# Cross attention's last batch in three parts over two queues, the mixture's input loaded ahead, and self attention's sums and constants moved earlier

## Chip, cores and metric

One core of a Trainium2 chip runs the whole program, six stages of a transformer block pair, in one launch. The metric is the device time of that launch in microseconds (us); lower is better. The program is written by hand for each engine: TensorE (PE, matmuls), VectorE (DVE), ScalarE (ACT), GpSimd (POOL) and SyncE (SP, which issues most DMAs). Engines meet only at semaphores; within one engine the order of the program text is the order of execution. ACT and POOL have DMA queues of their own besides SP's.

## The reference

The input x has 8 batches of 256 tokens of 512 features, 2048 tokens in all. Six sublayers follow each other, each behind a layer norm and added to x:

```python
x = x + _L0_attn_ref(_layernorm(x, axis=-1), ...)      # gated linear recurrence
x = x + _L0_xattn_ref(_layernorm(x, axis=-1), ctx_2048, mask, mask, ...)   # cross attention
x = x + _L0_ffn_ref(_layernorm(x, axis=-1), ...)       # mixture of 8 experts, 2 per token
x = x + _L1_attn_ref(_layernorm(x, axis=-1), ...)      # causal self attention, 16 heads
x = x + _L1_xattn_ref(_layernorm(x, axis=-1), ctx_2048, ctx_2048)          # attention over channels
x = x + _L1_ffn_ref(_layernorm(x, axis=-1), ...)       # 16 experts, 2 per token, and a shared one
```

The change touches the second, third and fourth. Cross attention has 16 heads of 16 channels (of the 256 rows of a batch) and 512 positions; the mixture takes the two best experts of each token by a router and adds their outputs with the router's weights; self attention works on 256 sequences of eight tokens, with a bias on queries, keys, values and the dense layer.

## The kernel before, in words

**Cross attention** (`cross_attend`) works through 8 batches (B) of 4 groups of 4 heads. For each group PE forms scores twice (once for the row maxima on DVE, once for the exponentials on ACT) and the products with the values; the value matrix has an extra column, so that a row with the sums of the exponentials comes out too. ACT copies each group's result to `total` (`read_out`, L1051). Division and residual are done a batch at a time and one batch late: SP spreads the rows of sums over partitions (`spread_sums`, L852, four DMAs), DVE inverts them (L1011, L1013), SP stores the inverses to DRAM (L858) and loads them back as broadcasts (L863, four DMAs), POOL multiplies and adds x (L1111, L1117), and SP stores x (`store_x`, L845, four DMAs of 16 partitions each). For the last batch all of this stands behind the loop, and DVE does the product and the sum (L1033, L1036). All of SP's part is in one program order, among the loads of the coming groups.

**The mixture** (`moe`) then loads all of x into SBUF, token 16p + g in partition p, as eight DMAs of two tokens a partition (L1833, L1837), with the identity, the router's weights and constants in between and behind on the same queue. One batch of cross attention is 256 tokens, thus 16 partitions. DVE takes statistics (`statistics`, L2117) and normalizes (L2129) in lots of four tiles, PE transposes (L1910) and forms the router's scores, DVE ranks them. SP then loads the weights of three experts (`load_expert`), and through `prefetch` the four weight matrices of self attention (L1152), and stores empty rows (L1871). Tokens are gathered by expert, 128 to a tile. For each tile PE forms gate and up (L2002), transposes the next tile (L1992) and forms the down product (L2010); DVE multiplies gate and up (L2249) and copies the result into one of two buffers (L2255); SP stores it to `y_rows` (L1883). The handshake on these buffers is:

```python
with sp.Fori(first, end) as n:
    sp.wait_ge(scattered, 16 * n + 1)      # L1881: every store before has landed
    sp.sem_inc(y_free, 1)
    sp.wait_ge(y_done, n + 2)
    sp.dma_start(by_slot[0][bass.ds(n * P, P)], y[:, ...]).then_inc(scattered, 16)
```

DVE copies result n once `y_free` is n + 1, and PE forms the down product of tile n once result n - 1 is copied. After the last tile of expert e, SP loads expert e + 3 into the buffers that e has left.

**Self attention** (`self_attend`) first loads six constants on SP (L1230, L1231), among them one that broadcasts rows of 128 bytes. It runs 16 steps of 128 tokens. For each token POOL gathers the two rows of the mixture (`gather`, L1446); DVE adds them to x with their weights (L1352), takes statistics (L1356, L1359), POOL forms the power -1/2 (`power`, L1438), DVE normalizes (L1361): all of this is `normalize(n + 2)`, called in step n after the context is divided (L1408) and ahead of the bias on the next values. PE's order in a step is: scores (L1272), query and key of step n + 1 (L1253), context (L1285), values of n + 1 (L1259), transposes of the context (L1294), transposes of xn of n + 2 (L1243), the dense product (L1302), which waits for ACT's copy of the transposed context (L1335). POOL adds the dense bias (L1464) after xn is read.

## Time and profile before

| | us |
|---|---|
| median of 3 runs (2007.1 to 2011.79) | 2008.52 |
| profiled execution | 2010.97 |
| its span, first to last instruction | 2009.2 |
| PE busy | 1757.9 |
| DVE busy | 975.6 |
| ACT busy | 650.4 |
| POOL busy | 458.9 |

The page lists busy times by engine, groups of instructions by line, and DMAs. The timeline gives start and duration of instructions, with the idle time of the engine ahead of them and what ended it in brackets; instructions of one kind that follow each other are merged into one row. SPq is SP's queue: such a row is the time to issue DMAs, not to move them. The list of waits sums idle time by what it waited for. The table by stretches gives, for each stretch of time, busy time of each engine, the clock granted to PE as a share of 2.4 GHz, the mean busy share of the 16 DMA engines and the GB/s that they moved.

### The profile page before, as it was taken

The numbers are of one execution on the slowest core, as the hardware profiler recorded it, in microseconds if no ns is written. First come the engines' busy times: TensorE is split into PE (matmuls) and PEld (weight loads), VectorE is DVE, ScalarE is ACT, GpSimd is POOL, SyncE is SP. The second block draws the span as 40 slices with busy tenths as digits, with TensorE's granted clock in tenths as the row PEclk, the third lists the DMA queues.
The fourth block names the chain that finished last, engine by engine and source line by source line (L and its number), as shares of the span: only waits on it lengthen the run. The fifth ranks groups of instructions, "written<-read, shape, count | busy, mean of one in ns | idle before, by whom it ended". The sixth has DMA issues, their size and how long they took to land. (4 is left out here: it accounts for less than half of the span.)

```text
span 2009.2 us, 38201 instructions
## 1 busy us (share of the span) xinstructions
PE 1757.9 (87%) x13196; PEld 1093.2 (54%) x13196; DVE 975.6 (49%) x1878; ACT 650.4 (32%) x1181; POOL 458.9 (23%) x566
## 2 busy tenths in 40 slices
PE   6994958999999914999969999978979999999987
PEld 5882431222222213888856766743444458888866
DVE  5566977888888444222225555536654211111111
ACT  3561432777777812322211111102221012222211
POOL 1001224244444411410012122100011112332332
PEclk9996986999999956999979999989989999999989
DMA  3013899588885349643121111004251036485652
GB/s 128 11 42 144 291 289 156 95 133 130 132 132 91 43 144 328 206 152 107 45 76 41 38 47 38 31 22 153 93 195 51 21 116 188 106 237 149 170 117 37
DMA packets 141471, 237.29 MB, mean 118 GB/s; under 512 B 24096, under 2 KB 70104, under 8 KB 140752
## 3 DMA queue, kind: packets, MB, share of 16 engines
q1 hardware_dynamic: 103216, 167.49, 32.0%
q0 software_dynamic: 18784, 43.40, 9.6%
q10 hardware_dynamic: 19392, 25.43, 3.6%
q8 instruction: 40, 0.66, 0.1%
q14 instruction: 39, 0.32, 0.1%
HBM read 166.04 MB, written 69.57 MB: 117 GB/s over the span
## 5 line engine op out<-in xcount | busy, mean ns | idle before, releaser
L2002 PEld LDWEIGHTS moe_gu_ps<-moe_xsT,moe_wgu 128*128 128x128 f32 (+1 forms) x3104 | 359.2, 188 | 44.6 <-issue 43.3
L2002 PE MATMUL moe_gu_ps<-moe_xsT,moe_wgu 128*128 128x128 f32 (+1 forms) x3104 | 362.3, 276 | 4.5 <-issue 3.8
L1006 DVE TENSOR_REDUCE xatt_neg_max<-xatt_s_ps 128x1 f32<-128x512 f32 x512 | 318.6, 684 | 57.7 <-PE xatt_s_ps L932 57.3
L1065 ACT ACTIVATE xatt_probs<-xatt_s_ps 128x1024 f32<-128x1024 f32 x256 | 250.9, 1020 | 94.3 <-PE xatt_s_ps L949 94.2
L2249 DVE TENSOR_TENSOR moe_act_t<-moe_gate,moe_gu_ps 128x128 f32<-128x128 f32 (+1 forms) x194 | 55.4, 287 | 284.6 <-ACT moe_gate L2077 284.6
L2010 PE MATMUL moe_y_ps<-moe_wd,moe_act_t 128*128 128x512 f32 (+1 forms) x388 | 182.4, 601 | 6.6 <-DVE moe_act_t L2249 6.6
L2077 ACT ACTIVATE moe_gate<-moe_gu_ps 128x128 f32<-128x128 f32 (+1 forms) x194 | 53.6, 276 | 390.1 <-PE moe_gu_ps L2002 390.0
L2300 POOL DMA_INDIRECT moe_ring<-moe_xn,moe_slot_token x92 | 88.7, 965 | 184.6 <-ACT moe_xs L2066 52.6
L932 PE MATMUL xatt_s_ps<-xatt_k,xatt_q 102*128 102x512 bf16 x320 | 110.1, 386 | 1.4 <-DVE xatt_neg_max L1006 0.6
L2010 PEld LDWEIGHTS moe_y_ps<-moe_wd,moe_act_t 128*128 128x128 f32 (+1 forms) x388 | 68.6, 193 | 64.1 <-issue 38.9
L932 PE MATMUL xatt_s_ps<-stacks_k,stacks_q 102*128 102x512 bf16 x192 | 76.3, 440 | 27.4 <-DMA xatt_ident<-in_ident 24.9
L949 PE MATMUL xatt_s_ps<-xatt_q,xatt_k 105*128 105x512 bf16 x320 | 94.6, 379 | 0.8 <-ACT xatt_probs L1065 0.2
L2313 POOL DMA_INDIRECT out<-moe_y,moe_slot_row x32 | 50.8, 1587 | 176.3 <-DVE moe_y L2257 97.8
L2257 DVE TENSOR_SCALAR moe_y<-moe_y_ps,moe_slot_weight 128x512 f32 x40 | 30.0, 751 | 120.0 <-PE moe_y_ps L2010 100.5
L1952 PE MATMUL moe_gu_ps<-moe_ring,moe_wgu 128*128 128x512 f32 (+1 forms) x192 | 85.6, 606 | 1.2 <-ACTq L2051 1.2
L941 PE MATMUL xatt_out_ps<-xatt_probs,xatt_v 128*32 128x512 f32 x640 | 85.2, 604 | 0.7 <-ACT xatt_probs L1065 0.7
L932 PEld LDWEIGHTS xatt_s_ps<-xatt_k,xatt_q 102*128 102x128 bf16 x320 | 24.9, 97 | 97.4 <-DVE xatt_neg_max L1006 63.9
L1550 PE MATMUL cattn_s_ps<-cattn_xn,cattn_src 128*128 128x512 f32 x128 | 57.8, 607 | 12.2 <-DVE cattn_xn L1592 12.2
L1910 PE MATMUL moe_y_ps<-moe_ident,moe_ring 128*128 128x128 f32 x128 | 23.0, 340 | 50.6 <-DMA moe_rw<-in_moe_router 39.6
L932 PEld LDWEIGHTS xatt_s_ps<-stacks_k,stacks_q 102*128 102x128 bf16 x192 | 15.9, 99 | 93.3 <-DVE xatt_neg_max L1006 50.6
L1253 PE MATMUL sattn_q_ps<-sattn_xT,attn_wq 128*128 128x128 f32 x512 | 64.2, 286 | 0.9 <-ACT sattn_xT L1326 0.9
L1446 POOL DMA_INDIRECT sattn_result<-y_rows,attn_pos x32 | 33.9, 1061 | 134.2 <-POOLq L53 126.3
(267 smaller groups left out, 2658.0 us busy)
## 6 DMA issues: line engine op xcount, KB each, us to landing
moe_wd<-in_moe_w_down SPq DMA_DIRECT2D x24, 512.0 KB, 7.4
moe_wgu<-in_moe_w_gate SPq DMA_DIRECT2D x16, 704.0 KB, 4.8
moe_wgu<-in_moe_w_up SPq DMA_DIRECT2D x16, 704.0 KB, 6.7
y_rows<-moe_y SPq DMA_DIRECT2D x37, 256.0 KB, 2.2
v_aug<-xproj_v_out SPq DMA_DIRECT2D x8, 1024.0 KB, 5.1
moe_xn<-moe_ring ACTq DMA_DIRECT2D x8, 1024.0 KB, 7.0
k_parts<-xproj_part ACTq DMA_DIRECT2D x16, 384.0 KB, 6.4
q_parts<-xproj_part ACTq DMA_DIRECT2D x16, 384.0 KB, 3.6
```

What stands on the lines that cost most here:

```text
L932: nc.tensor.matmul(s1_ps[:, s1_bank(g, job)], q[slot][0:MAX_ROW, h, t * P:(t + 1) * P], k[slot][0:MAX_ROW, h, :], start=True, stop=True).t ...
L941: mm = nc.tensor.matmul(out_ps[at, :], v[slot][:, t, at], probs[:, 2 * (t % 2) + h // 2, h % 2], start=(t == 0), stop=(t == S_TILES - 1), ...
L949: mm = nc.tensor.matmul(s2_ps[:, pair, r], k[slot][0:DEPTH, h, t * P:(t + 1) * P], q[slot][:, h, :], start=True, stop=True)
L1006: nc.vector.tensor_reduce(neg_max[g % 2][:, j:j + 1], s1_ps[:, bank], AX.X, ALU.max, negate=True).then_inc(max_done, 1)
L1065: nc.scalar.activation(probs[:, u % 4], s2_ps[:, u % 2], ACT.Exp).then_inc(exp_done, 1)
L1253: mm = nc.tensor.matmul(out[:, m * P:(m + 1) * P], w[:, c, m * P:(m + 1) * P], xT[s][:, c], start=(c == 0), stop=(c == DC - 1))
L1550: mm = nc.tensor.matmul(s_ps[:, e], src[s][:, c, e * P:(e + 1) * P], xn[s][:, c], start=(c == 0), stop=(c == CC - 1))
L1952: mm = nc.tensor.matmul(gu_ps[0:size, 2 * (m % 2) + g], sgu[:, g, c, at:at + size], xT[:, c, b * BLK:(b + 1) * BLK], start=(c == 0), stop= ...
L2002: mm = nc.tensor.matmul(gu_ps[0:size, m, g * P:(g + 1) * P], wgu[s][:, g, c, at:at + size], xsT[:, c], start=(c == 0), stop=(c == DC - 1))
L2010: mm = nc.tensor.matmul(y_ps[:, 0], act_t[0:size, m], wd[s][0:size, m], start=(m == 0), stop=(m == FT - 1))
L2249: nc.vector.tensor_tensor(act_t[0:size, m], gate[0:size, m], gu_ps[0:size, m, P:2 * P], ALU.mult).then_inc(act_done, 1)
L2300: pool.indirect_dma_start(ring[:, at:at + D], None, xn_rows[:, :], bass.IndirectOffsetOnAxis(ap=slot_token[:, n:n + 1], axis=0)).then_inc( ...
```

## The change

Cross attention: the last batch (B - 1) goes through division and residual in three parts, groups 0 and 1, group 2, and group 3, each with a tile for its sums, semaphores of its own and its own slot in `inverses`. Parts 0 and 1 are begun on SP during the last batch; of part 2, SP issues the DMAs of two heads and ACT those of the other two. DVE inverts part 0 and finishes it, inverts 1 and 2, finishes 1 and 2.

The x of the mixture is a tile that exists during cross attention already, and is loaded from there (`next_rows`): partitions 0 to 79 in batch 6 between two of SP's other steps, 80 to 95 after the store of batch 5, and 96 to 127 in two DMAs once the last stores have landed. The mixture's eight loads are gone; its first statistic, and the store of the empty rows, wait for all four loads.

`prefetch` moves from ahead of the store of the empty rows to behind the results of expert 0 and ahead of the load of expert 3, and takes the six constants of self attention with it.

In self attention `normalize` is split: sums and statistics are `prepare`, which is called for the tile after, n + 3, behind the bias on the values; what is left of `normalize` stands where it stood. POOL adds the dense bias ahead of the power and gathers of the next tile, five tiles ahead in place of four.

```diff
@@ cross_attend
+        PARTS_AT = ((0, 2), (2, 3), (3, 4))
+        den_part = [st.sb(f"den_part{i}", [P, GROUP * GROUPS * D // P]) for i in range(len(PARTS_AT))]
...
+        def spread_part(eng, i, heads=range(GROUP)):
+            g0, g1 = PARTS_AT[i]
+            eng.wait_ge(den_set, len(PARTS_AT))
+            eng.wait_ge(out_read, 1 + GROUPS * (B - 1) + g1)
+            rows = ROW_TILE // GROUPS
+            for h in heads:
+                row = ROW_TILE * h + HD
+                eng.dma_start(den_part[i][ROW_TILE * h + rows * g0:ROW_TILE * h + rows * g1],
+                              total[1][row:row + 1, g0:g1].rearrange("p g (j c) -> p (g j) c", j=rows)).then_inc(part_sums[i], 16)
+        def store_part_inverses(eng, i):
+            eng.wait_ge(last_inv, i + 1)
+            eng.dma_start(inverses[B - 1 + i].rearrange("h (j c) -> (h j) c", j=ROW_TILE), den_part[i][:]).then_inc(part_stored[i], 16)
+        def load_part_inverses(eng, i, heads=range(GROUP)):
+            g0, g1 = PARTS_AT[i]
+            eng.wait_ge(part_stored[i], 16)
+            eng.wait_ge(ratio_done, B)
+            eng.sem_inc(parts_seen[i], 1)
+            for h in heads:
+                eng.dma_start(inv[ROW_TILE * h:ROW_TILE * h + HD, g0:g1],
+                              inverses[B - 1 + i, h:h + 1, g0 * D:g1 * D].to_broadcast([HD, (g1 - g0) * D]).rearrange(
+                                  "p (g t) -> p g t", g=g1 - g0)).then_inc(part_inv[i], 16)
+        def store_part(eng, i, heads=range(GROUP)):
+            g0, g1 = PARTS_AT[i]
+            eng.wait_ge(part_x[i], 1)
+            for h in heads:
+                eng.dma_start(out_view[B - 1, h][:, g0:g1],
+                              x[1][ROW_TILE * h:ROW_TILE * h + HD, g0:g1]).then_inc(part_out[i], 16)
+        def next_rows(eng, p0, p1, r0=0, r1=16):
+            eng.dma_start(x_next[p0:p1, r0:r1],
+                          x_out[16 * p0:16 * p1].rearrange("(p r) t -> p r t", r=16)[:, r0:r1]).then_inc(x_here, 16)
...
+                        if known and b == B - 2 and g == 1:
+                            next_rows(sp, 0, 16 * (B - 3))
                         if g == 0:
                             spread_sums(b - 1, 1 - s)
                         if g == 1:
                             spread_inverses(b - 1)
+                    if known and b == B - 1:
+                        spread_part(sp, 0)
+                        store_part_inverses(sp, 0)
+                        load_part_inverses(sp, 0)
+                        spread_part(sp, 1)
                     if not first:
                         store_x(b - 1, 1 - s)
...
+                            if known and b == B - 2:
+                                next_rows(sp, 16 * (B - 3), 16 * (B - 2))
                             load_x(b + 1, 1 - s)
...
-                spread_sums(B - 1, 1)
-                spread_inverses(B - 1)
-                store_x(B - 1, 1)
+                store_part_inverses(sp, 1)
+                spread_part(sp, 2, range(GROUP // 2))
+                load_part_inverses(sp, 1)
+                store_part(sp, 0)
+                load_part_inverses(sp, 2, range(GROUP // 2))
+                store_part(sp, 1)
+                store_part(sp, 2, range(GROUP // 2))
...
+                for i in range(len(PARTS_AT)):
+                    sp.wait_ge(part_out[i], 16 * GROUP)
+                sp.sem_inc(sp_seen, 1)
+                for r in (0, 8):
+                    next_rows(sp, 16 * (B - 2), P, r, r + 8)
...
+                invert_part(0)
+                finish_part(0)
+                invert_part(1)
+                invert_part(2)
+                finish_part(1)
+                finish_part(2)
...
+                late = range(GROUP // 2, GROUP)
+                spread_part(act, 2, late)
+                store_part_inverses(act, 2)
+                load_part_inverses(act, 2, late)
+                store_part(act, 2, late)
@@ SelfAttendWeights.load
+        for dst, src in zip(self.sb, self.drams):
+            sp.dma_start(dst[:], src.rearrange("(c p) e -> p c e", p=P)).then_inc(self.loaded, 16)
+        for dst, src in self.others:
+            sp.dma_start(dst[:], src).then_inc(self.loaded, 16)
@@ self_attend
                     if more:
                         bias_v(n + 1, 1 - s)
+                    if not isinstance(n, int) or n + 3 < STEPS:
+                        prepare(n + 3, 1 - s)
                     dve.wait_ge(based, n + 1)
                     dve.wait_ge(d_full, n + 1)
...
-                for n in range(FIRST):
-                    normalize(n, n)
-                dve.wait_ge(loaded, 16 * LOADS)
+                prepare(0, 0)
+                normalize(0, 0)
+                prepare(1, 1)
+                normalize(1, 1)
+                dve.wait_ge(weights.loaded, weights.count)
...
                 bias_v(0, 0)
-                lookahead_pairs(dve, STEPS, step, 2)
+                prepare(2, 0)
+                lookahead_pairs(dve, STEPS, step, 4)
...
                 for n in range(STEPS):
-                    if n + FIRST < STEPS:
-                        power(n + FIRST, n % 2)
-                    if n + 4 < STEPS:
-                        gather(n + 4)
                     pool.wait_ge(xn_done, n + 1)
                     pool.sem_inc(xn_seen, 1)
                     nc.gpsimd.tensor_tensor(tile(n), tile(n), bd[:], ALU.add).then_inc(based, 1)
+                    if n + 3 < STEPS:
+                        power(n + 3, (n + 1) % 2)
+                    if n + 5 < STEPS:
+                        gather(n + 5)
@@ moe
-                if prefetch is not None:
-                    prefetch(sp)
                 if by_slot is not None:
-                    for i in range((A - CERTAIN + 1) // 2):
-                        sp.wait_ge(x_in_tiles[i], 16)
+                    sp.wait_ge(*x_here)
...
+                        if e == 0:
+                            prefetch(sp)
                         if e + WSLOTS < E:
                             load_expert(e + WSLOTS)
...
-                        if x_in is not None and n % 2 == 0:
-                            dve.wait_ge(x_in_tiles[n // 2], 16)
+                        if x_here is not None and n == 0:
+                            dve.wait_ge(*x_here)
+                            dve.sem_inc(stats_seen, 1)
```

## Rows read from the trace of the kernel before

**Rows 1.** The page's part 1: busy time, share, instructions, by engine.

```profile
PE 1757.9 (87%) x13196; PEld 1093.2 (54%) x13196; DVE 975.6 (49%) x1878; ACT 650.4 (32%) x1181; POOL 458.9 (23%) x566
```

**Rows 2.** Timeline of all engines, hand-over to the mixture: start, us, engine, line.

```profile
707.60 2.42 SPq L852 DMA_DIRECT2D xatt_den<-xatt_total  x4
711.31 0.55 DVE L1011 RECIPROCAL xatt_den<-xatt_den 128x64 f32<-128x64 f32 x1 [29.85 <-DMA xatt_den<-xatt_total]
...
712.15 0.36 SPq L858 DMA_DIRECT2D inverses<-xatt_den  x1
713.72 1.73 SPq L863 DMA_DIRECT2D xatt_inv<-inverses  x4
720.01 2.50 DVE L1033 TENSOR_TENSOR xatt_total<-xatt_total,xatt_inv 128x512 f32<-128x512 f32 x4 [7.88 <-DMA xatt_inv<-inverses]
...
724.94 2.67 SPq L845 DMA_DIRECT2D x<-xatt_x  x4
732.16 0.36 SPq L1833 DMA_DIRECT2D attn_x<-x  x1
...
735.75 1.28 DVE L2117 BATCH_NORM_STATS2 moe_stats<-attn_x 128x6 f32<-128x512 f32 x2 [2.79 <-DMA attn_x<-x]
...
742.10 1.88 DVE L2129 TENSOR_SCALAR moe_ring<-attn_x,moe_mean_var,moe_rstd 128x512 f32<-128x512 f32 x4
...
746.48 5.24 PE L1910 MATMUL moe_y_ps<-moe_ident,moe_ring 128*128 128x128 f32 x24 [39.57 <-DMA moe_rw<-in_moe_router]
...
767.91 0.29 DVE L2148 TENSOR_REDUCE moe_most<-moe_r_ps 128x16 f32<-128x128 f32 x1 [9.24 <-PE moe_r_ps L1929]
```

**Rows 3.** Timeline of PE and SP in the first mixture's experts.

```profile
798.09 5.70 PE L2002 MATMUL moe_gu_ps<-moe_xsT,moe_wgu 128*128 128x128 f32 x32 [0.69 <-ACT moe_xsT L2070]
...
830.94 0.40 SPq L1811 DMA_DIRECT2D moe_wgu<-in_moe_w_gate  x1
...
835.13 3.73 PE L2002 MATMUL moe_gu_ps<-moe_xsT,moe_wgu 128*128 128x128 f32 x32
...
836.56 0.37 SPq L1883 DMA_DIRECT2D y_rows<-moe_y  x1
...
850.59 1.88 PE L2010 MATMUL moe_y_ps<-moe_wd,moe_act_t 128*128 128x512 f32 x4
```

**Rows 4.** Waits of PE in self attention's steps: us in all, times, longest.

```profile
PE sattn_xT_ps L1243 <- DVE sattn_xn L1361: 15.4, 14, 1.9
```

**Rows 5.** Line 845, cross attention's stores of x: from issue to landing.

```profile
DMA to landing us min/median/max: 2.9/3.5/4.3
```

**Rows 6.** Table by stretches: busy times, granted clock, DMA share, GB/s.

```profile
727.00:728.00 1.00, 0.00 (x0) 0.00 (x0) 0.00 (x0) 0.00 (x0) 0.00 (x0) 0.50 0.96 107
728.00:729.00 1.00, 0.00 (x0) 0.00 (x0) 0.00 (x0) 0.00 (x0) 0.00 (x0) 0.50 0.96 178
796.00:800.00 4.00, 3.03 (x13) 2.63 (x14) 0.00 (x0) 1.34 (x3) 1.08 (x2) 0.50 1.03 412
...
836.00:838.00 2.00, 2.00 (x20) 2.00 (x19) 0.51 (x2) 0.28 (x1) 0.45 (x1) 1.00 1.06 384
```

**Rows 7.** DMA issues, us to landing: stores of results, all, then 828 to 842.

```profile
y_rows<-moe_y SPq DMA_DIRECT2D x37, 256.0 KB, 2.2
...
y_rows<-moe_y SPq DMA_DIRECT2D x2, 256.0 KB, 4.3
```

**Rows 8.** Timeline of POOL and DVE at the start of self attention.

```profile
1022.38 0.95 POOL L1446 DMA_INDIRECT sattn_result<-y_rows,attn_pos  x1 [0.30 <-issue]
...
1029.17 0.75 DVE L1352 SCALAR_TENSOR_TENSOR attn_x<-sattn_result,attn_pos_weights,attn_x 128x512 f32<-128x512 f32 x1 [2.37 <-DMA sattn_result<-y_rows,attn_pos]
```

**Rows 9.** Line 1446, the gathers of self attention: from issue to landing.

```profile
DMA to landing us min/median/max: 3.3/3.6/6.8
```

**Rows 10.** Timeline of PE in step 14, which normalizes no later tile.

```profile
1325.15 3.70 PE L1259 MATMUL sattn_v_ps<-attn_wv,sattn_xT 128*128 128x512 f32 x8
1328.69 0.60 PE L1294 MATMUL sattn_k_ps<-sattn_ident,sattn_ctx 128*128 128x128 f32 x4
1330.16 3.70 PE L1302 MATMUL sattn_q_ps<-attn_wd,sattn_ctxT 128*128 128x512 f32 x8 [0.88 <-ACT sattn_ctxT L1335]
```

More of the change, by code:

```diff
@@ L819, in cross_attend @@
         out_view = x_out.rearrange("(b g h d) t -> b h d g t", g=GROUPS, h=GROUP, d=HD)
+        parts_seen = [st.sem(f"parts_seen{i}") for i in range(3)]
         def by_batch(eng, body, pairs):
@@ L1021, in batch @@
                             inverse(b - 1)
+                for i in range(len(PARTS_AT)):
+                    nc.vector.memset(den_part[i][:], 1.0).then_inc(den_set, 1)
                 for m in range(AHEAD):
@@ L1305, in _ @@
                 pe.wait_ge(weights.loaded, weights.count)
-                pe.wait_ge(loaded, 16 * LOADS)
                 transpose_x(0, 0)
@@ L1452, in _ @@
                 pool.wait_ge(consts, 2)
-                for n in range(FIRST):
-                    power(n, n)
+                for n in range(FIRST + 1):
+                    power(n, n % 2)
                     gather(n + 2)
-                pool.wait_ge(loaded, 16 * LOADS)
+                pool.wait_ge(weights.loaded, weights.count)
                 for n in range(STEPS):
-                    if n + FIRST < STEPS:
-                        power(n + FIRST, n % 2)
-                    if n + 4 < STEPS:
-                        gather(n + 4)
                     pool.wait_ge(xn_done, n + 1)
@@ L1661, in chunked, with moe @@
     return [(at, min(P, f - at)) for at in range(0, f, P)]
-def moe(nc, name, order, x, x_in, router_w, bias, w_gate, w_up, w_down, shared, consts, xn_rows, rows, prefetch=None, by_slot=None):
+def moe(nc, name, order, x, x_here, router_w, bias, w_gate, w_up, w_down, shared, consts, xn_rows, rows, prefetch=None, by_slot=None):
     E, _, F = w_gate.shape
@@ L2382, in build @@
     with Stage(nc, "attn") as st:
-        weights = SelfAttendWeights(st, *(a[f"attn_{n}"] for n in ("wq", "wk", "wv", "wd")))
         x3 = st.sb("x", [P, NT * D])
+        x3_here = st.sem("x_here")
+        with Stage(nc, "stacks") as ss:
+            stacks = Stacks(ss, range(3))
+            cross_project(nc, x1, a["ctx"], a["mask"], a["mask_cols"], a["xattn_wq"], a["xattn_bq"], a["xattn_wk"], a["xattn_bk"],
+                          a["xattn_wv"], a["xattn_bv"], q_parts, k_parts, q_mask, k_mask, v_aug, stacks)
+            cross_attend(nc, x1, a["mask_den"], q_parts, k_parts, q_mask, k_mask, v_aug, stacks, inverses, a["ident"], x2,
+                         x3[:].rearrange("p (r t) -> p r t", r=NT), x3_here)
+        weights = SelfAttendWeights(st, *(a[f"attn_{n}"] for n in ("wq", "wk", "wv", "wd", "bqk", "bv", "bd", "seen", "other")),
+                                    a["ident"])
         pos = st.sb("pos", [P, TOP, NT], I32)
```

102 lines of the change are left out of this document (49 added, 53 removed).

## The prediction, made before the changed kernel was run

> **What bounds the kernel now.** I read the page first: TensorE (PE) is busy 87% of the span [rows 1], so time is to be had where PE stands still or runs at the lower clock. Then three stretches that the diff touches, in order of time, by the timeline. The hand-over from cross attention to the first mixture [rows 2]: from the first issue of the last row sums at 707.60 to PE's first matmul of the router at 746.48 PE does nothing. The reader sees a chain in which one thing runs at a time: four issues of sums, DVE's reciprocal, a store of the inverses, four loads of them, DVE's multiply and add, four stores of x, the stage's end, x loaded anew, statistics, and PE, released not by x but by the router's weights, which SP queued behind all eight loads of x. Next the experts [rows 3]: PE goes from tile to tile without a gap, SP loads the next expert's weights at 830.94 and stores a result per tile. Last, self attention: the list of waits shows PE idle 15.4 us in 14 of 16 steps for xn of the tile after next [rows 4].
>
> **The hand-over.** Before, the last store of x starts near 726.95 (724.94 and three of the four issues of 2.67 [rows 2]) and lands 3.5 later [rows 5], at 730.45. After, only the last of the four groups goes through the whole chain, in two queues of two issues each. Sums: 0.6 an issue, the last starts at 708.2 in place of 709.4; landing as before 1.9 later (711.31 less 709.4), 710.1. Reciprocal and product 0.84 (711.31 to 712.15), store of inverses 1.57 (712.15 to 713.72): 712.5. Here ACT's queue is free, but SP still has part one's loads (1.73) and part zero's stores (2.67) to issue. They begin when part one's inverses are back, which I estimate at 709.4, behind the stores of batch 6; so SP's two last loads start at 713.8 and 714.25, 1.3 late. Their landing: 5.0 today after the last issue (720.01 less 715.0) for four times the bytes; I take 2.7 (716.9), nearer to the 2.9 that is the least in [rows 5]. DVE a quarter of 4.93: 718.2. Two stores a queue: the last starts at 718.9 and lands, a quarter of the bytes, in an estimated 2.4: 721.3, 9.2 earlier. Ends: 5.8 earlier if the loads still take 5.0 and the stores 3.5, 10.5 earlier if SP isn't late.
>
> Then x. Rows 0 to 95 of the partitions are loaded during batches 6 and 7, 3.1 MB of DMA. That pushes back the inverses of batches 5 and 6 on SP by up to some 9 us (2.6 MB at the 384 GB/s of a full load to the 107 of 16 partitions [rows 6] is 7 to 24 us of moving); what depends on them is GpSimd's division and the residual, which nothing but later stores wait for, so I put it at nothing; were that cover gone, placing the maxima for batch 7 would be late by the same few microseconds. The last 32 partitions, 1.05 MB in two DMAs, are issued at 721.4, and the statistics wait for all of it. 0.52 MB to 128 partitions took 3.6 (732.16 to 735.75), of it 1.4 at 384 GB/s, so 2.2 is fixed. No row shows 32 neighbouring partitions. 16 partitions move at 107 GB/s, two such groups at once at 178 [rows 6]; I take 178 as the nearest: 5.9 and 2.2, x here at 729.5; at 107 it would be 733.3, at 384 726.2. The statistics start 6.3 earlier (ends, with those of the chain: 10.7 earlier, 1 later).
>
> The Trainium skill, "SBUF — State Buffer", Door 1: the DMA port swizzle, says that bandwidth follows the ports that the partitions reach, four for 16 neighbours (104 GB/s measured) and eight for 32 (189 GB/s); the trace agrees for 16 with 107. By its 189 the load would take 0.3 less, an estimate from that page.
>
> PE gains more than DVE. First normalized tile: 742.10 and 0.47, that is 6.8 after the first statistic; now the router's weights are loaded with nothing large behind which to queue, so PE starts at 736.3 in place of 746.48, 10.2 earlier. From there to DVE's first look at the logits it needs 21.4 (767.91 less 746.48). Before, PE had a stock of normalized tiles; after, it follows DVE, and I take off an estimated 0.7 for tiles not there yet. Term: -9.5, ends -3 and -14.
>
> **Self attention's weights and constants move.** The four weight loads leave the stretch after the routing, where nothing waited for them: 0 gained. They and six loads of constants now stand on SP between the results of expert 0 and the weights of expert 3. Counted: 4.19 MB of weights, 0.87 of constants, 1.57 of expert 3, 6.6 MB ahead of the next result's store on the same queue. Who waits: SP tells DVE that a result buffer is free only when the store before has landed. There are two buffers. Take 830.94 [rows 3] as zero: the store of tile 5 comes behind the backlog, the copy of tile 7 needs it landed, and PE's product of tile 8, due at 850.59, needs that copy. So there is cover of 18.9. Price: 6.6, the store and an estimated five gathers that run besides (0.26 MB each) make 8.2 MB, at 384 GB/s 21.4; with 2.2 fixed, and an estimated 1.4 for first issue and the constants' 128-byte pieces, the store lands at 25. Then 0.8 for the copy: 25.8 less 19.65 is 6.2 of idle PE. After a long idle stretch the granted clock is 0.50, 1.2 GHz [rows 6], and the first tile's up and gate products take 5.70 in place of 3.73 [rows 3]; product, transposes and the rest of about 5.7 us at half rate cost an estimated 2.8. Term: +9.0. Ends: 0 (the backlog fits the cover), and +15 at 300 GB/s. I take 384 since that row is a load of an expert beside gathers.
>
> A load ahead on the same queue does hold the store: its landing is 4.3 around 830.94 and 2.2 over all [rows 7]. The Trainium skill, "DMA: Bandwidth & Descriptors", Queues, rings and completion order, speaks against the new place: each engine consumes a queue's descriptors in ring order. The trace agrees (4.3 against 2.2). By that rule the hold stands as computed; without it the sum is that of rival one.
>
> **The start of self attention.** The six loads of constants are gone there. The second gather, issued at 1022.38, was summed at 1029.17 [rows 8], 6.8 later, where the median gather lands in 3.6 [rows 9]; the sum would start at 1026.1. Term: -3.1, ends -1.5 and -3.5. New there is the third tile's sum and statistics ahead of the first softmax on DVE, an estimated 3 us, hidden behind PE's products of query and key for step 1.
>
> **The steps.** Sums, statistics and GpSimd's power of the tile after next now come a step earlier, so DVE normalizes right after the context. PE then waits for ACT's copy of the context instead: in step 14, which has no xn, that wait is 0.88 from transposes to product [rows 10]. Four transposes of xn fit in it, 0.5 (the four of 1328.69 are modelled at 0.60, overlapping). 0.38 is left: 15.4 [rows 4] less 14 times 0.38 is 10.1. The moved work on DVE, some 3 us, lies beside PE's product of 3.70 [rows 10]; without that cover the gain would go back step by step. The bias add on GpSimd moves beside DVE's softmax; nothing there is short of time. Term: -10.1, ends -7 and -12.
>
> **Sum.** -9.5 + 9.0 - 3.1 - 10.1 = -13.7. The profiled execution took 2010.97 (span 2009.2), so 1997.3; the median of the three runs is 2008.52, 2.45 below it, so 1994.8.
>
> **Rivals.** One: the backlog fits the cover of 18.9 (faster drain, or SP's store overtaking). For it: DMA has run at 412 GB/s [rows 6]; against: even at that 8.2 MB take 19.9, more than the cover before anything fixed. 1994.8 less 9.0 is 1985.8. Two: the steps keep their length, because another wait, DVE late for the last add or gathers late, takes the place of xn. For it: DVE's own list gets longer between value bias and add; against: PE works 3.70 there. 1994.8 and 10.1: 2004.9. Three, slower: the same hold on the results' store, but the backlog drains at 178 GB/s as the hand-over's stores did [rows 6]. Landing then at 49.7 (8.2 MB in 46.1, and 3.6), idle 30.9, with the clock 33.7, against gains of 22.7: 2019.5. It decides from a landing at 38.8, a drain under 233 GB/s. Against: weight loads to 128 partitions in the same phase show 384.
>
> **How the numbers follow.** Forecast 0.58, rival one 0.22, two 0.12, three 0.08. A measurement of this kernel can tell about 0.2%, 4 us. Rival two lies on that bound, half of it no change. Faster 0.84, the same 0.08, slower 0.08. The range takes in rival one with the long end of the hand-over's gain, and rival two: 1983 to 2005.
>
> **What would show it.** First statistic near 729.5 and PE's router near 736; a PE gap of about 6 in the first mixture some 19 us after expert 0's last store, with a store of a result landing after 20 us or more; a second sum of self attention some 3.7 after its gather's issue in place of 6.8; waits of PE for xn gone, those for the context's copy at 0.3 to 0.4 in 14 steps. Wrong if there is no such gap, if the last 32 partitions come as slowly as 16 do, or if PE still waits a microsecond a step before the transposes of xn.

## The result, and the profile after

The changed kernel takes 2003.14 us (median of 11 runs), the kernel before beside it 2009.26 (11 runs). The ratio is 0.9966 (95% interval 0.9958 to 0.9975), 6.8 us less, where 13.7 less was forecast. The profiled execution took 2004.9 with a span of 2003.1, 6.1 below the span before; where these 6.1 come from is read here at eight points of the program that both traces have. The page's first part answers [rows 1]:

```profile
PE 1766.4 (88%) x13196; PEld 1097.2 (55%) x13196; DVE 978.2 (49%) x1885; ACT 649.6 (32%) x1181; POOL 457.0 (23%) x566
```

Points of the kernel before that the earlier rows lack, from the timelines of ACT, PE and DVE (start, us, engine, line): the last read-out of cross attention, the first tile of expert 0, the last result of the first mixture, the first and the last scores of self attention.

```profile
706.98 0.60 ACT L1051 ACTIVATE xatt_total<-xatt_out_ps 128x512 f32<-128x512 f32 x1 [1.19 <-PE xatt_out_ps L941]
796.28 1.12 PE L1992 MATMUL moe_t_ps<-moe_ident,moe_xs 128*128 128x128 f32 x4 [9.15 <-ACT moe_xs L2066]
1016.21 0.69 DVE L2255 COPY moe_y<-moe_y_ps 128x512 f32 x1 [1.75 <-PE moe_y_ps L2010]
1048.92 1.29 PE L1272 MATMUL sattn_s_ps<-sattn_k,sattn_q 32*32 32x32 f32 x128
1333.80 1.29 PE L1272 MATMUL sattn_s_ps<-sattn_k,sattn_q 32*32 32x32 f32 x128
```

The same points, with those that answer to [rows 2, 3, 8], in the timelines of the changed kernel:

```profile
705.39 0.60 ACT L1132 ACTIVATE xatt_total<-xatt_out_ps 128x512 f32<-128x512 f32 x1 [1.19 <-PE xatt_out_ps L1005]
720.27 0.79 SPq L875 DMA_DIRECT2D attn_x<-x  x2
728.42 2.47 DVE L2204 BATCH_NORM_STATS2 moe_stats<-attn_x 128x6 f32<-128x512 f32 x4 [4.93 <-DMA attn_x<-x]
734.65 3.80 PE L1996 MATMUL moe_y_ps<-moe_ident,moe_ring 128*128 128x128 f32 x16 [29.33 <-DVE moe_ring L2216]
759.29 0.29 DVE L2235 TENSOR_REDUCE moe_most<-moe_r_ps 128x16 f32<-128x128 f32 x1 [11.57 <-PE moe_r_ps L2015]
783.80 1.11 PE L2078 MATMUL moe_t_ps<-moe_ident,moe_xs 128*128 128x128 f32 x4 [5.29 <-ACT moe_xs L2152]
785.60 6.58 PE L2088 MATMUL moe_gu_ps<-moe_xsT,moe_wgu 128*128 128x128 f32 x32 [0.69 <-ACT moe_xsT L2156]
...
1018.08 0.69 DVE L2342 COPY moe_y<-moe_y_ps 128x512 f32 x1 [1.75 <-PE moe_y_ps L2096]
1024.19 0.95 POOL L1540 DMA_INDIRECT sattn_result<-y_rows,attn_pos  x1 [0.30 <-issue]
1027.73 0.75 DVE L1439 SCALAR_TENSOR_TENSOR attn_x<-sattn_result,attn_pos_weights,attn_x 128x512 f32<-128x512 f32 x1 [0.73 <-DMA sattn_result<-y_rows,attn_pos]
1046.35 1.29 PE L1359 MATMUL sattn_s_ps<-sattn_k,sattn_q 32*32 32x32 f32 x128
1328.46 1.29 PE L1359 MATMUL sattn_s_ps<-sattn_k,sattn_q 32*32 32x32 f32 x128
```

Each start after, less that before, and the step from one point to the next:

| point | after less before | of the stretch | forecast |
|---|---|---|---|
| last read-out of cross attention | -1.6 | -1.6 | 0 |
| look at the logits | -8.6 | -7.0 | -9.5 |
| first tile's transposes | -12.5 | -3.9 | 0 |
| expert 0 over (first issue behind it on SP) | -11.6 | +0.9 | 0 |
| last result of the mixture | +1.9 | +13.5 | +9.0 |
| first scores of self attention | -2.6 | -4.4 | -3.1 |
| last scores | -5.3 | -2.8 | -10.1 |
| end of the span | -6.1 | -0.8 | 0 |

The -1.6 of the first row stands already at 225 us, in a stage that the change doesn't touch (227.23 before, 225.65 after, for the same products), so it is the difference of two executions. Two terms carry most of the miss: the mixture is held longer, and the steps of self attention hardly get shorter. A gain of 3.9 that had been put at nothing makes up a third of it.

**The hold.** SP's queue, DVE and PE of the changed kernel around the loads of self attention's weights (timelines; in the brackets, the idle time before and what ended it):

```profile
819.34 0.40 SPq L1247 DMA_DIRECT2D attn_wq<-in_attn_wq  x1
...
821.92 3.75 SPq L1247 DMA_DIRECT2D attn_wd<-in_attn_wd  x1
825.71 3.21 SPq L1249 DMA_DIRECT2D attn_ident<-in_ident  x1
...
832.25 0.44 SPq L1249 DMA_DIRECT2D attn_kept<-in_attn_other  x1
832.73 7.37 SPq L1903 DMA_DIRECT2D moe_wgu<-in_moe_w_gate  x1
...
843.23 0.69 DVE L2342 COPY moe_y<-moe_y_ps 128x512 f32 x1 [15.30 <-SPq L1965]
843.43 12.64 SPq L1967 DMA_DIRECT2D y_rows<-moe_y  x4
...
844.17 3.78 PE L2096 MATMUL moe_y_ps<-moe_wd,moe_act_t 128*128 128x512 f32 x4 [10.71 <-DVE moe_act_t L2336]
847.74 4.53 PE L2088 MATMUL moe_gu_ps<-moe_xsT,moe_wgu 128*128 128x128 f32 x32
```

SP's issues, 0.40 for the first, stood for 3.75, 3.21 and 7.37 us. So SP didn't come round to its next result before 843, and the copy of tile 6, which needs SP to have come round, waited 15.3 us for SP itself, not for a store to land. Behind it PE stood 10.7 us and then ran its next products in 3.78 and 4.53, in place of 1.88 and 3.73 [rows 3].

**The steps.** The waits of PE in self attention (us in all, times, longest):

```profile
PE sattn_xT_ps L1330 <- DVE sattn_xn L1450: 13.5, 1, 13.5
PE sattn_q_ps L1389 <- ACT sattn_ctxT L1421: 7.9, 16, 0.9
```

The 14 waits for xn of [rows 4] are gone but for the stage's start, those for the context's copy are 0.44 in 14 steps. By these waits the steps would be some 9 us shorter. But the scores themselves, 1.29 in every step before, now take 1.82 in steps 1 to 11. Step 2 in the timeline of POOL and PE, before (first fence) and after (second):

```profile
1083.87 0.95 POOL L1446 DMA_INDIRECT sattn_result<-y_rows,attn_pos  x1 [0.30 <-issue]
...
1086.77 1.29 PE L1272 MATMUL sattn_s_ps<-sattn_k,sattn_q 32*32 32x32 f32 x128
```

```profile
1083.35 1.00 POOL L1540 DMA_INDIRECT sattn_result<-y_rows,attn_pos  x1 [0.19 <-issue]
1083.72 1.82 PE L1359 MATMUL sattn_s_ps<-sattn_k,sattn_q 32*32 32x32 f32 x128
1084.65 0.95 POOL L1540 DMA_INDIRECT sattn_result<-y_rows,attn_pos  x1 [0.30 <-issue]
```

Before, both gathers were done 1.95 ahead of the scores; after, the second one starts beside them. That is a suspicion; the runs below test it.

### The profile page after: what moved, and what is told of

Read it like the earlier page. It is cut to its first block and busy times, and to the rows that moved or that the text cites. A ratio compares the mean times of both kernels' runs of the same rounds, so it can differ in the third digit from the quotient of the medians.

```text
span 2003.1 us, 38234 instructions
## 1 busy us (share of the span) xinstructions
PE 1766.4 (88%) x13196; PEld 1097.2 (55%) x13196; DVE 978.2 (49%) x1885; ACT 649.6 (32%) x1181; POOL 457.0 (23%) x566
## 5 line engine op out<-in xcount | busy, mean ns | idle before, releaser
L996 PE MATMUL xatt_s_ps<-stacks_k,stacks_q 102*128 102x512 bf16 x192 | 76.3, 440 | 26.9 <-DMA xatt_ident<-in_ident 24.6
L1389 PE MATMUL sattn_q_ps<-attn_wd,sattn_ctxT 128*128 128x512 f32 x128 | 62.3, 632 | 7.9 <-ACT sattn_ctxT L1421 7.9
L2342 DVE COPY moe_y<-moe_y_ps 128x512 f32 x37 | 25.6, 692 | 80.7 <-PE moe_y_ps L2096 65.4
```

What stands on the lines that cost most here:

```text
L996: nc.tensor.matmul(s1_ps[:, s1_bank(g, job)], q[slot][0:MAX_ROW, h, t * P:(t + 1) * P], k[slot][0:MAX_ROW, h, :], start=True, stop=True).t ...
L1389: mm = nc.tensor.matmul(d_ps[:], ctxT[:, c], wd[:, c], start=(c == 0), stop=(c == DC - 1))
```

## The experiments

All start from the changed kernel. Ratios are against the kernel before, run on the same chip; the changed kernel's own is 0.9966.

**1. The loads at their old place** (ahead of the wait for x in SP's list, constants too).

```diff
                 for e in range(WSLOTS):
...
                     load_expert(e)
+                if prefetch is not None:
+                    prefetch(sp)
...
-                        if e == 0:
-                            prefetch(sp)
```

> The changed kernel, with the four weights and six constants of self attention issued where the weights stood before: ahead of the routing's end, not behind the results of expert 0. If the backlog on SP's queue costs what the two traces say (the first mixture ends 13.5 us later against its own expert 0 than before), PE finds no gap in tiles 5 to 8 and the mixture is 13.5 shorter; but the gathers of the first tiles then share the DMA engines with the weights again, and the first tile's rows come 9.1 us after the slot numbers (before: 796.28 less 787.17) in place of 5.3 (783.80 less 778.55), up to 2.3 more for 0.87 MB of constants at 384 GB/s. Net -9.6 to -7.3, 1993.5 to 1995.8 on the median of 2003.1. Rival: the hold is no matter of the backlog (PE waits in tile 6 for its own reasons); then the gap stays and the time is 2003 or more.

Measured: 1995.37 us, ratio 0.9928 (0.9914 to 0.9942), 7.6 below the changed kernel (0.0038 of 2009). From the first issue behind expert 0 to the last copy of the mixture it takes 185.3 us, as before (1016.21 less 830.94), where the changed kernel takes 198.7 (1018.08 less 819.34). PE's wait for the first tile's rows is back at what it was before:

```profile
PE moe_t_ps L2078 <- ACT moe_xs L2152: 9.1, 1, 9.1
```

So both readings hold: the loads' place costs the 13.5, and taking them from behind the routing was worth 3.9 that the forecast had put at nothing. The difference, 9.6, is what its trace shows (1993.6 of span against 2003.1); the times, with the width of both intervals, agree with it.

**2. The loads spread**, one weight behind the load of each of experts 4 to 7, the constants after expert 5.

```diff
-                        if e == 0:
-                            prefetch(sp)
                         if e + WSLOTS < E:
                             load_expert(e + WSLOTS)
+                        prefetch(sp, e)
...
+    def load(self, sp, e):
+        if e in range(1, 5):
+            sp.dma_start(self.sb[e - 1][:], self.drams[e - 1].rearrange("(c p) e -> p c e", p=P)).then_inc(self.loaded, 16)
+        if e == 5:
+            for dst, src in self.others:
+                sp.dma_start(dst[:], src).then_inc(self.loaded, 16)
```

> The changed kernel, with self attention's four weights issued one by one behind the loads of experts 4 to 7, and the six constants behind the results of expert 5. If only what exceeds the cover costs time (1.05 and 1.57 MB at 384 GB/s are 6.8 us, against a cover of 13.2 us from the last store of an expert to the copy of the tile after next), there is no hold: -13.5 us, 1989.6 on the median of 2003.1, and the first tile keeps its earlier gathers. Rival: every load ahead of a result's store on SP's queue is paid for wherever it stands; four times 2.7 us are then paid, 2000.

Measured: 1992.04 us, ratio 0.9904 (0.9890 to 0.9918), 12.5 below the changed kernel. The stretch is 185.3 again, no wait for a result is left in the mixture, and the first tile keeps its early rows:

```profile
PE moe_t_ps L2078 <- ACT moe_xs L2152: 5.3, 1, 5.3
```

The same bytes on the same queue cost nothing when they come in pieces that fit the cover.

**3. The loads by GpSimd's queue**, on the same condition. Expert 3's weights, which stay on SP's queue, now go ahead of them (816.96 against 820.75) and not behind.

```diff
-                        if e == 0:
-                            prefetch(sp)
...
                             gather(n + AHEAD - READY)
+                        if n == 27:
+                            pool.wait_ge(y_done, 6)
+                            pool.sem_inc(seen_pool, 1)
+                            prefetch(pool)
                         tell_ready(n)
```

> The changed kernel, with the ten loads of self attention's weights and constants issued at the same point (when the last result of expert 0 has been copied) but by GpSimd on its own queue, not by SP. The same bytes move in the same stretch; only the queue ahead of the results' stores is free of them. If the hold is SP's queue (its issues stand still and the store comes last), the store of tile 5 is issued within a few microseconds and the hold of 11.1 to 13.5 us falls to 2 or less: 1990 to 1993. Rival: the DMA engines are full with these 5 MB whoever issues them, and the store waits for its share: then the hold stays at 8 or more, 1998 to 2003.

Measured: 1991.29 us, ratio 0.9900 (0.9884 to 0.9915), 13.3 below the changed kernel. Timelines of SP and POOL:

```profile
816.96 0.40 SPq L1903 DMA_DIRECT2D moe_wgu<-in_moe_w_gate  x1
...
820.75 0.85 POOL L1247 DMA_DIRECT2D attn_wq<-in_attn_wq  x1
...
822.61 25.19 SPq L1967 DMA_DIRECT2D y_rows<-moe_y  x4
...
826.49 1.24 POOL L1249 DMA_DIRECT2D attn_kept<-in_attn_other  x1
```

One row of its table by stretches (from and to, length, busy times of PE, weight loads, DVE, ACT and POOL, granted clock, DMA share, GB/s):

```profile
826.00:828.00 2.00, 2.00 (x13) 1.47 (x12) 0.69 (x1) 0.51 (x1) 1.72 (x3) 1.00 1.03 404
```

The DMA engines are as full as they were, at 404 GB/s, yet SP's three loads are issued in 0.40 to 1.39, its next stores in 0.34 to 0.37, and the first of these follows 5.7 after the first load. GpSimd, which issues the ten loads, takes 0.59 to 1.24 for each. The stretch is 187.0: 1.7 of the hold are left. So most of the hold lay in SP's queue and the issues on it. Full DMA engines are not without effect: SP waits 11.2 for that first store to land, 2.2 being the usual [rows 7], but the cover takes that up and PE stands 1.5. The Trainium skill, "DMA: Bandwidth & Descriptors", Queues, rings and completion order, says that each DMA engine serves the queues for which it has work in turn, a packet at a time; this run agrees, with 1640 packets from SP's queue and 1989 from GpSimd's between 820 and 845.

**4. The mask left out of the early loads**, and loaded at the start of self attention as before.

```diff
+        self.early = self.others[:-1]
...
-        for dst, src in self.others:
+        for dst, src in self.early:
             sp.dma_start(dst[:], src).then_inc(self.loaded, 16)
...
             def _(sp):
+                dst, src = weights.others[-1]
+                sp.dma_start(dst[:], src).then_inc(weights.loaded, 16)
                 with sp.Fori(0, STEPS) as n:
```

> The changed kernel, with the additive mask (0.26 MB in 2048 pieces of 128 bytes) loaded at the start of self attention again, the other constants and the weights early as in the change. If the hold in the first mixture goes by bytes, 0.26 MB less at 384 GB/s shorten it by 0.7 us; if the small pieces drain as slowly as 836 to 842 shows (329, 231 and 156 GB/s in place of 390), by 2.5 to 3.5. At the start of self attention the second gather is late again by up to 3.3 us if the mask was what delayed it, and on time if the other constants were. Net between -3.5 and +2.6 on 2003.1.

Measured: 2000.38 us, ratio 0.9947 (0.9931 to 0.9963), an interval that overlaps the changed kernel's. The stretch is 197.3, a hold of 12.0. In the profiles of the changed kernel and of seven experiments that leave the mixture's experts alone the hold is 11.1 to 13.5, so neither the time nor the hold tells what the small pieces cost. The drain does: from 18 to 22 us after the first load the DMA engines move 359 to 363 GB/s here, and 131 to 280 in those eight profiles with the mask among the loads. The product that the hold makes late comes 22.6 after the first load, against 23.4 to 24.8. So the mask, by its bytes and its pieces, costs 0.8 to 2.2 of the hold in the traces. Clear is the other half too: with the mask loaded in the stage, the second gather is still summed 3.5 after its issue (1017.79 to 1021.33), so the mask alone was not what delayed it before.

**5 and 6. Gathers behind the scores, one step too early.** Two runs held GpSimd's gathers back by a condition one step too early, which was always met; they only put the gathers 0.1 us later.

```diff
                     if n + 5 < STEPS:
+                        pool.wait_ge(s_full, n + 1)
+                        pool.sem_inc(turn_seen, 1)
                         gather(n + 5)
```

The other run has `k_full, n + 2` in that wait.

> The changed kernel, with GpSimd's two gathers of self attention's step held until PE has finished the scores of that step. In the trace of the changed kernel the 128 small products of the scores take 1.82 us in eleven steps and 1.29 in the other five, and just those eleven have the second gather (0.95 us on GpSimd) beside them; before, both gathers were done 1.9 us ahead of the scores. If the gather's instruction is what slows them, all sixteen take 1.29, a step takes 18.42 in place of 18.95, and the time falls by 11 times 0.53, 5.8 us, to 1997.3. Rival: the scores are slow because PE no longer idles for xn ahead of them, and so has less time to fetch their instructions; then they stay at 1.82 and the time at 2003.

> The changed kernel, with GpSimd's two gathers of a step held until PE has finished the keys of the next step, so that they run beside the 128 small products of the context (1.29 us in every step so far). If a gather beside a dense run of small products slows that run, whichever it is, the context takes about 1.8 in eleven steps, the scores 1.29 in all, and a step still lasts about 18.95. Rival: something of the scores alone (their operands, just written by VectorE) was slow; then the context stays at 1.29 and a step lasts 18.42.

Measured: 2000.66 us, ratio 0.9948 (0.9936 to 0.9961), for the first; 2000.58 in the only execution of the second. In both the scores of steps 1 to 11 take 1.52 to 1.55 and the context stays at 1.29. Neither rival is decided by that, but with the second gather starting 1.00 into the scores, not 0.91 to 0.93, they are 0.29 faster, and from the first scores to the last it is 279.0, 3.1 less than in the changed kernel.

**7 and 8. The same with the right step**: `s_full, n + 2` (behind the scores that run beside them) and `k_full, n + 3` (beside the context of the step).

> The changed kernel, with GpSimd's gathers held until the scores that run beside them are finished: those of the step after the one that the two runs before this named, whose condition had long been met, so that their gathers still ran beside the scores, 0.1 us later (the scores took 1.53 in place of 1.82). If the second gather's start beside the scores is what slows them, all sixteen now take 1.29, a step 18.42, and the time is 11 times 0.53, 5.8 us, below the changed kernel's 2003.1: 1997.3. Rival: the scores are slow because PE comes to them without an idle stretch ahead; then they stay at 1.53 or more and the time at 2000.6.

> The changed kernel, with GpSimd's gathers held until PE has finished the keys of the step after, so that they start beside the 128 small products of the context. If a gather that starts beside a dense run of small products slows that run, whichever it is, the context takes 1.5 to 1.8 in eleven steps and the scores 1.29 in all. Rival: only the scores can be slowed; then both take 1.29 and a step lasts 18.42.

Measured: 1998.35 us, ratio 0.9941 (0.9926 to 0.9957), about 5 below the changed kernel, for the first; 1997.26 in the only execution of the second. Timelines of PE and POOL, the first run and then the second:

```profile
1100.93 1.29 PE L1359 MATMUL sattn_s_ps<-sattn_k,sattn_q 32*32 32x32 f32 x128
1102.14 3.84 PE L1340 MATMUL sattn_q_ps<-sattn_xT,attn_wq 128*128 128x128 f32 x32
...
1103.14 0.99 POOL L1540 DMA_INDIRECT sattn_result<-y_rows,attn_pos  x1 [2.79 <-PE sattn_s_ps L1359]
```

```profile
1108.57 1.52 PE L1372 MATMUL sattn_xT_ps<-sattn_v,sattn_probs_t 32*32 32x32 f32 x128
...
1109.55 0.99 POOL L1540 DMA_INDIRECT sattn_result<-y_rows,attn_pos  x1 [10.12 <-PE sattn_k_ps L1340]
```

In the first, all sixteen scores take 1.29 and from the first to the last of them it is 276.25 us (1045.68 to 1321.93), against 282.11 in the changed kernel: 5.86, eleven times 0.53. The query products (3.84), which now have the gathers beside them, are no slower. In the second the scores take 1.29 too, and the context 1.51 to 1.52 in eleven steps. So a gather that starts beside 128 small products slows them, the scores and the context alike; the rival, that the scores are slow because PE comes to them without an idle stretch, falls, as they take 1.29 without one.

**9. PE kept busy ahead of the router.**

```diff
                 pe.wait_ge(router_loaded, 16 * 3)
+                if x_here is not None:
+                    for n in range(26):
+                        nc.tensor.transpose(y_ps[:, 0, 0:P], ident[:], ident[:])
```

> The changed kernel, with 26 transposes of the identity on PE ahead of the router, into a bank that the router overwrites, while PE waits for the first normalized tiles. If the lower granted clock in PE's first 9 us of the router (0.50 from 734 to 742) is what took 3.2 us of the hand-over's gain, the clock is 1.00 when the tiles come, the way from the first router transposes to the look at the logits falls from 24.6 us to 21.4 or less, and the time falls by 3 to 4: 1999 to 2000. Rival: the tiles come too slowly from VectorE for PE to gain by the clock; then the way stays near 24 and the time at 2003.

Measured: 2003.68 us, ratio 0.9961 (0.9947 to 0.9974): no difference from the changed kernel that can be told. Table by stretches and DVE's timeline:

```profile
732.00:734.00 2.00, 1.54 (x14) 1.30 (x12) 1.97 (x7) 0.00 (x0) 0.90 (x1) 1.00 0.00 0
738.00:740.00 2.00, 0.71 (x4) 0.71 (x5) 1.97 (x8) 0.56 (x1) 1.04 (x2) 0.71 0.91 342
740.00:742.00 2.00, 2.00 (x10) 1.05 (x12) 2.00 (x5) 1.19 (x2) 0.64 (x1) 0.50 0.22 74
```

```profile
728.55 2.47 DVE L2207 BATCH_NORM_STATS2 moe_stats<-attn_x 128x6 f32<-128x512 f32 x4 [4.80 <-DMA attn_x<-x]
757.95 0.29 DVE L2238 TENSOR_REDUCE moe_most<-moe_r_ps 128x16 f32<-128x128 f32 x1 [9.50 <-PE moe_r_ps L2015]
```

The clock is at 1.00 (2.4 GHz) when the first tiles come, but DVE gives PE four tiles and then two and a half us of statistics; PE idles, and by 740 the clock is at 0.50 (1.2 GHz) again. From the first statistic to the logits it is 29.40, in the changed kernel 30.87. That is no measure of the transposes, as this stretch differs from execution to execution of the same code: in the profiles of eight other experiments that leave it alone it is 28.44 to 28.86, in three 30.64 to 30.89. The clock makes the difference. PE's first product of the router in the changed kernel (first fence) and, with the first statistic and the logits, in experiment 12 (second fence; timelines of DVE and PE):

```profile
741.06 1.94 PE L2007 MATMUL moe_gu_ps<-moe_ring,moe_rw 128*32 128x512 f32 x8
```

```profile
729.26 2.47 DVE L2207 BATCH_NORM_STATS2 moe_stats<-attn_x 128x6 f32<-128x512 f32 x4 [4.84 <-DMA attn_x<-x]
741.05 1.06 PE L2010 MATMUL moe_gu_ps<-moe_ring,moe_rw 128*32 128x512 f32 x8
758.09 0.29 DVE L2238 TENSOR_REDUCE moe_most<-moe_r_ps 128x16 f32<-128x128 f32 x1 [9.52 <-PE moe_r_ps L2018]
```

PE starts at 734.65 in the one and at 735.50 in the other, and from 740 to 742 the granted clock is 0.50 in the one and 1.00 in the other. So the late clock took some 2 us of the changed kernel's profiled execution, and the transposes (29.40 here, 29.37 in experiment 13) only put this stretch between the two.

**10. None of x in advance**: the two early calls of `next_rows` away, four loads of all 128 partitions at the end.

```diff
-                for r in (0, 8):
-                    next_rows(sp, 16 * (B - 2), P, r, r + 8)
+                for r in (0, 4, 8, 12):
+                    next_rows(sp, 0, P, r, r + 4)
```

> The changed kernel, with none of x loaded in advance: all 128 partitions in four loads behind the last stores. If loading in advance is worth what it seems, the first statistic comes 13.1 us after the loads are issued (4.19 MB at 384 GB/s and 2.2 fixed) in place of 8.15 (720.27 to 728.42), and the time rises by 5 to 2008. Rival: the advance loads hold back cross attention's own transfers by as much as they save; then the last read-out comes earlier by some microseconds and the time stays near 2003.

Measured: 2007.51 us, ratio 0.9984 (0.9975 to 0.9994), 3.6 above the changed kernel. The loads are issued from 717.91, the first statistic starts at 730.60: 12.7, against 8.15 after. Loading in advance is worth 4.5 us there, and the time agrees (the intervals just meet). The rival, that the advance loads hold back cross attention, falls: from its first product to the last read-out it takes 398.0 without them and 398.0 in eight profiles with them (398.8 in that of the changed kernel).

**11. All of the last part on SP's queue**, ACT's half given to SP.

```diff
-                spread_part(sp, 2, range(GROUP // 2))
+                spread_part(sp, 2)
                 load_part_inverses(sp, 1)
+                store_part_inverses(sp, 2)
                 store_part(sp, 0)
-                load_part_inverses(sp, 2, range(GROUP // 2))
+                load_part_inverses(sp, 2)
                 store_part(sp, 1)
-                store_part(sp, 2, range(GROUP // 2))
+                store_part(sp, 2)
```

> The changed kernel, with all issues of the last group's part on SP's queue, none on ACT's. An issue there takes 0.9 for two sums of a part (1.82 for two at 707.63) and 0.4 for a load; two more sums, two more loads and two more stores of a part stand one behind the other: 1.8, 0.8 and 1.8, so x is stored 3 to 4.4 us later and the time is 2006 to 2007.5. Rival: the issues lie under the landings of the others anyway; then under 1 us.

Measured: 2006.72 us, ratio 0.9983 (0.9973 to 0.9993), 3.4 above the changed kernel. The load of x is issued at 723.43 in place of 720.27, but the last read-out comes later too (706.27, 705.39): from it to the load of x it is 17.2 in place of 14.9. So the second queue is worth 2.3 us in the traces, less than the 3 to 4.4 expected; the times, whose intervals touch, agree with either.

**12 and 13. The remedies together**: the loads spread and the gathers behind the scores (2 and 7), then with the transposes of 9 as well.

> The changed kernel, with the two remedies together: the weights and constants of self attention spread behind the loads of experts 4 to 7, and the gathers of self attention's steps behind the scores. They act in different stages, so their gains should add: 12.4 us (0.9904 against 0.9966 of the kernel before) and 5.8 us, 2003.1 less 18.2 is 1985. Rival: one takes from the other (gathers landing late once the steps are shorter); then above 1988.

> The two remedies together, and 26 transposes of the identity on PE ahead of the router. Their profile showed the logits 1.5 us earlier against the first statistic (29.40 in place of 30.87), while the ratio showed no difference that its interval could tell. If the 1.5 us reach the end, 1983.5, that is 1.5 below the version without them; rival: no difference.

Measured: 1983.05 us, ratio 0.9864 (0.9848 to 0.9881), and 1982.20, ratio 0.9860 (0.9844 to 0.9876). The two gains add, 20.5 us below the changed kernel where 12.5 and 5.8 make 18.3; the transposes make no difference that can be told. The version without them is some 1.4% below the kernel before and 1.0% below the changed one.

## Why the prediction was right and where it was wrong

The sign was right, the size was twice what came, and two terms failed by 4.5 and 7.3. That the time is not further off is luck in part: the 3.9 from behind the routing were put at nothing.

**The hand-over** (forecast -9.5, measured -7.0). The chain of the three parts ended about as worked out: x is loaded at 720.27, 721.9 with the 1.6 of the two executions, where 721.4 was forecast. Inside it two misses nearly cancel: SP's two last loads of inverses came 1.7 later than put down (713.93 and 1.6, for 713.8) and landed 0.7 sooner, and the last stores landed sooner too. The load to 32 partitions took 8.15 from its issue to the first statistic, 8.1 was forecast (721.4 to 729.5); the first statistic is 5.7 earlier than before, less the 1.6 (6.3 forecast), and PE starts 10.2 earlier, as forecast. The step that failed is the last one, "after, it follows DVE, and I take off an estimated 0.7 for tiles not there yet": from PE's start to the logits it takes 24.6, not 21.4, so 3.2 were to be taken off. Eight profiles of experiments with the same code there take 22.2 to 22.6, so 0.8 to 1.2 to take off, near the 0.7; in the changed kernel's and three others' (24.4 to 24.7) the clock stayed longer at 0.50 (experiment 9), which the step left out. What decides which of the two an execution gets, no run shows.

**The loads behind expert 0** (forecast +9.0, measured +13.5). That SP's queue holds the results back was right, and experiments 1 to 3 show it: with the loads away or in pieces the hold is gone, and with the loads on another queue 1.7 of it is left. The term was mis-sized in two steps. One is the drain, "the store lands at 25": the store of tile 5 was issued at 843.43 and landed 4.0 later, 28.1 after the first load, as the DMA engines moved 156 to 329 GB/s from 836 to 842 where 384 was reckoned; part of that is the mask's pieces (experiment 4). By the forecast's own sum 28.1 gives +12.0. The other is "the copy of tile 7 needs it landed, and PE's product of tile 8, due at 850.59, needs that copy. So there is cover of 18.9". That counted on SP being free as soon as it had issued. SP itself stood in its issues for 22 us (819.34 to 841.59), so the copy of tile 6 was late already, and with it the product of tile 7, one tile sooner: due 13.9 after the first issue (850.59 less 5.73, a tile's time, less 830.94), it came at 24.8, 10.9 late; the slow clock on the next two products adds 2.7 (1.9 and 0.8), as forecast (2.8).

**"0 gained"** for weight loads taken from behind the routing was wrong: -3.9. The gathers of the first tiles shared the DMA engines with them: they landed in 6.2 us before and in 3.6 after (medians), in 6.8 in experiment 1 and in 3.6 in experiment 2. These two, which differ in the loads' place, differ in PE's wait for the first tile by 9.1 against 5.3, and by 3.3 us of time.

**The start of self attention** (forecast -3.1, measured -4.4). The second gather is summed 3.5 after its issue in place of 6.8, 3.25 gained, as forecast. The other 1.1 is that the first query products took 5.63 in place of 6.77, part of them at the lower clock in either kernel; no run separated that.

**The steps** (forecast -10.1, measured -2.8). The mechanism was right: the waits for xn fell away, 0.44 is left a step where 0.38 was forecast, and with the scores undisturbed (experiment 7) the steps take 276.25, 8.6 less than before. The step that failed is "The bias add on GpSimd moves beside DVE's softmax; nothing there is short of time". It asked only whether GpSimd had time, not what PE does beside GpSimd's gathers. With power and gathers coming in another place of the step, the second gather starts beside the scores, and 5.9 of the 8.6 are given back. Rival two had the outcome nearly right (steps that keep their length) and the reason wrong: no wait took the place of the old one, the products themselves got slower, and so no list of waits shows it.

## What to carry to other kernels

A large load is not free because bandwidth is: count how long the engine that issues it stands in its issues, and whose next step needs that engine; cut it into pieces that fit the cover, or give it another queue. When a step is moved, lay it beside what every other engine does at that moment, also where they share no data: PE's durations have to be compared by group, since a slowed product stands in no list of waits. When an edit makes PE start sooner than its supplier can feed it, give the rest of its way a range, with the gaps and with the lower clock lasting longer: the same code took 22.2 to 24.7 us here. For the same reason read a small effect from several profiles, not from one pair.

## What the runs showed of the hardware that was not expected

- A gather issued by GpSimd that starts beside 128 products of 32x32 stretches them from 1.29 to between 1.51 and 1.82 us, by its place to a tenth of a microsecond; 32 products of 128x128 beside it keep their 3.84. What the two share, no run shows.
- An issue on SP's queue, 0.40 to 0.67 us for an expert's loads in the kernel before, stood 3.75 to 7.37 us behind the 3 to 5 MB issued ahead of it on that queue (up to 8.05 in the experiments). With those bytes on GpSimd's queue GpSimd's issues took 0.59 to 1.24, and SP's stores 0.34 to 0.37 beside them, with the DMA engines at 404 GB/s.
- With the mask, 0.26 MB in pieces of 128 bytes, among the loads, the DMA engines moved 131 to 280 GB/s near the end of the backlog, and 359 to 363 at the same distance without it. Even so the hold varied from 11.1 to 13.5 us between profiles of the same code in that stage.
- The same code from the first statistic to the logits took 28.4 to 28.9 us in eight profiles and 30.6 to 30.9 in four, the granted clock staying at 0.50 longer in the four.
